# History branch with channels on partitions in one pipeline, and relative-position attention by row groups, in a twelve-stage decoder

### What does this kernel compute?

```python
x = _layernorm(src, ln1_g, ln1_b)
q, k, v = (x @ w).reshape(B, S, 16, 16)         # for wq, wk, wv
p = (pe @ wp).reshape(2 * S - 1, 16, 16)
ac = jnp.einsum('bihd,bjhd->bhij', q, k)
bd_full = jnp.einsum('bihd,phd->bhip', q, p)
rel = jnp.arange(S)[:, None] - jnp.arange(S)[None, :] + (S - 1)
bd = bd_full[:, :, jnp.arange(S)[:, None], rel]
att = jax.nn.softmax((ac + bd) * scale, axis=-1)
src = src + jnp.einsum('bhij,bjhd->bihd', att, v).reshape(B, S, D) @ wo
x2 = _layernorm(src, ln2_g, ln2_b)
```

```python
eh = _gelu(_ln(historical_data @ hist_W + hist_b, hist_ln_g, hist_ln_b))   # 361 x 512
aw = _gelu(eh @ ctx_W1 + ctx_b1) @ ctx_W2 + ctx_b2                         # 361 x 1
aw = jax.nn.softmax(aw, axis=1)
cc = jnp.sum(eh * aw, axis=1)                                              # 512
```

### What was edited?

Relative positions: the q projection, the loop of the position products and the call of the general attention go. `self_heads` takes the second layer norm with gain and shift, and position products: four parts for each batch, each of four products of 32 partitions with 199 columns, copied by DVE and ACT to a staging buffer, stored to HBM by halves of a batch and read back skewed. Twelve parts (three batches) stand ahead of the pipeline, the other twenty are interleaved with it. The mask's place in the fused add-and-maximum is taken by the positions.

History branch: the mean over channels is taken out of weights and bias ahead of the pipeline; the projection puts channels on partitions, so transposes go. The variance is a sum of squares (DVE squares, POOL adds, PE sums over partitions); the power runs on POOL, and PE spreads the result over all partitions. The logits come out of PE on all 128 partitions at once, with the column of weights repeated; softmax and weighted sum run on all partitions, the sum on DVE with an accumulator. All 8 batches are one software pipeline.

```diff
-def self_heads(nc, st, name, w, bias=None, mask=None, conv=None):
+def self_heads(nc, st, name, w, bias=None, mask=None, conv=None, xT=None, inner=None, between=None):
...
+        staged = sb("staged", [S, STAGED, H // 2, REL]) if between else None
+        bd = sb("bd", [S, 2, H, S]) if between else None
...
+            bd_stored, bd_loaded = (s.bd_stored0, s.bd_stored1, s.bd_stored2), (s.bd_loaded0, s.bd_loaded1)
+            bd_bank = lambda part: 2 * (part % 4) if part < 4 * AHEAD else 0
+            bd_tile = lambda part, i: st.ps[0:S, bd_bank(part) + i, 0:2 * REL]
+            staged_tile = lambda part, i: staged[:, part // 2 % STAGED, 4 * (part % 2) + 2 * i:4 * (part % 2) + 2 * i + 2, :].rearrange("q h r -> q (h r)")
...
+            def load(sp, j):
+                for unit in (2 * j, 2 * j + 1):
+                    sp.wait_ge(bd_stored[unit % STAGED], 16 * (unit // STAGED + 1))
+                if j >= 2:
+                    sp.wait_ge(s.masked_ready, G * (j - 1))
+                sp.dma_start(bd[:, j % 2], between.skewed(j)).then_inc(bd_loaded[j % 2], 16)
...
+                        for unit in (2 * j, 2 * j + 1):
+                            sp.wait_ge(s.bd_first_copied, 2 * unit + 2)
+                            sp.wait_ge(s.bd_second_copied, 2 * unit + 2)
+                            sp.dma_start(between.rows(j)[:, (unit % 2) * (H // 2):(unit % 2 + 1) * (H // 2), :], staged[:, unit % STAGED]).then_inc(bd_stored[unit % STAGED], 16)
+                        if j < 2:
+                            load(sp, j)
+                    for j in range(LOADED, B):
+                        load(sp, j)
...
+                def positions(part):
+                    j, q = divmod(part, 4)
+                    m = q // 2
+                    if part % (4 * HALF) == 0:
+                        pe.wait_ge(s.q_even_copied, KT * (j // HALF + 1))
+                        pe.wait_ge(s.q_odd_copied, KT * (j // HALF + 1))
+                    if part >= 4 * AHEAD:
+                        pe.wait_ge(s.masked_ready, G * (j - AHEAD) + 2)
+                        pe.wait_ge(s.bd_first_copied, part)
+                        pe.wait_ge(s.bd_second_copied, part)
+                    elif part >= 4:
+                        pe.wait_ge(s.bd_first_copied, part - 3)
+                        pe.wait_ge(s.bd_second_copied, part - 3)
+                    for par in range(2):
+                        for i in range(2):
+                            r = 2 * (q % 2) + i
+                            group = slice(SLOT * r, SLOT * (r + 1))
+                            last = pe.matmul(st.ps[0:S, bd_bank(part) + i, par * REL:(par + 1) * REL], q_pad[group, par, m, j, :], between.pT[group, m, :],
+                                             start=True, stop=True, tile_position=(SLOT * r, 0))
+                    last.then_inc(s.bd_ready, 1)
...
+                if between:
+                    pe.wait_ge(s.k_copied, KT)
+                    for part in range(4 * AHEAD):
+                        positions(part)
+                    pe.wait_ge(s.bd_first_copied, 4 * AHEAD)
+                    pe.wait_ge(s.bd_second_copied, 4 * AHEAD)
...
+                    more = between and j + AHEAD < B
+                    if more:
+                        positions(4 * (j + AHEAD))
+                    if 1 <= j <= B:
                         on_the_side("inv", j - 1)
+                    if more:
+                        positions(4 * (j + AHEAD) + 1)
                     if j < B:
                         if conv:
                             convolve(G * j + 2)
                         turn(G * j)
+                    if more:
+                        positions(4 * (j + AHEAD) + 2)
                     if j + 1 < B:
                         on_the_side("v", j + 1)
                     if j < KT:
                         on_the_side("k", 1, j)
+                    if more:
+                        positions(4 * (j + AHEAD) + 3)
...
+                def copy_positions(part):
+                    act.wait_ge(s.bd_ready, part + 1)
+                    wait_staged(act, part)
+                    act.activation(staged_tile(part, 1), bd_tile(part, 1), ACT.Copy).then_inc(s.bd_second_copied, 1)
...
+                def copy_positions(part):
+                    dve.wait_ge(s.bd_ready, part + 1)
+                    wait_staged(dve, part)
+                    dve.tensor_copy(staged_tile(part, 0), bd_tile(part, 0)).then_inc(s.bd_first_copied, 1)
...
+                    if between and r == 0:
+                        dve.wait_ge(bd_loaded[j % 2], 16 * (j // 2 + 1))
                     for n in range(G):
-                        last = dve.tensor_tensor_reduce(s_sb[:, g % 3, n, :], score_bank(r)[:, n, :], conv.mask if conv else mask, 1.0, -3 * MASKED,
+                        if between:
+                            add = bd[:, j % 2, head(r, n), :]
+                        else:
+                            add = conv.mask if conv else mask
+                        last = dve.tensor_tensor_reduce(s_sb[:, g % 3, n, :], score_bank(r)[:, n, :], add, 1.0, -3 * MASKED,
                                                         ALU.add, ALU.min, nmax[:, g % 3, n:n + 1])
...
-                with nc.Fori(0, B // TURN) as turn, stage_sems(nc, ["q_spread", "bd_ready", "bd_copied0", "bd_copied1", "bd_stored0",
-                                                                    "bd_stored1"], looped=True) as s, nc.Block() as block:
-                    pairs = H // 2
...
                     def _(pe):
-                        for n in range(TURN * pairs):
-                            j, g = divmod(n, pairs)
-                            if g == 0:
-                                pe.wait_ge(s.q_spread, (j + 1) * KT)
-                            if n >= 4:
-                                pe.wait_ge(s.bd_copied0 if n % 2 == 0 else s.bd_copied1, n // 2 - 1)
-                            for i in range(2):
-                                h = 2 * g + i
-                                last = pe.matmul(st.ps[0:S, n % 4, i * REL:(i + 1) * REL], q_pad[:, j % 2, h, :], pT[:, h // 8, :], start=True, stop=True)
-                            last.then_inc(s.bd_ready, 1)
...
-                rows = scratch[b, S - 1:S - 1 + S * (PITCH - 1)].rearrange("(i c) -> i c", c=PITCH - 1)
-                return rows[:, 0:H * ROW].rearrange("i (h r) -> i h r", r=ROW)[:, :, 0:S]
-            w = weights(st, "f5")
-            attention(nc, st, "l1f", H, 16, False, w, xT=x1T, inner=InnerNorm(st.w["f5g2"][0:S, :], st.w["f5s2"][0:S, :], x2T), bd=skewed, per_turn=B)
+                return bass.AP(tensor=scratch.tensor, offset=b * S * PITCH + S - 1, ap=[[PITCH - 1, S], [REL, H], [1, S]])
+            self_heads(nc, st, "l1f", weights(st, "f5"), xT=x2T, inner=InnerNorm(st.w["f5g2"][0:S, :], st.w["f5s2"][0:S, :], x2T),
+                       between=Between(pT=pT, rows=position_rows, skewed=skewed))
...
-            ctx_cur, ccT = sb2("hist_cur", [P, TURN, KT, KEYS]), sb2("ccT", [P, CT, B])
-            eh, ehT, g1T = sb2("eh", [KROWS, TURN, NT, C]), sb2("ehT", [P, TURN, CT, KEYS]), sb2("g1T", [P, TURN, KEYS])
-            hstats, hmv = sb2("hstats", [KROWS, NT, TURN, 6]), sb2("hmv", [KROWS, NT, TURN, 2])
-            hvar, hrstd = sb2("hvar", [KROWS, NT, TURN]), sb2("hrstd", [KROWS, NT, TURN])
-            aw, awmax, awsum, awinv = sb2("aw", [1, TURN, KEYS]), sb2("awmax", [1, TURN]), sb2("awsum", [1, TURN]), sb2("awinv", [1, TURN])
...
+            KEPT = 6
+            eh, sq = sb2("eh", [P, KEPT, CT, KEYS]), sb2("sq", [P, 2, CT, KEYS])
+            sq_sum, g1T, aw = sb2("sq_sum", [P, 2, KEYS]), sb2("g1T", [P, 2, KEYS]), sb2("aw", [P, 4, KEYS])
+            hvar, hrstd, rstd_wide = sb2("hvar", [KROWS, 2, NT]), sb2("hrstd", [KROWS, 2, NT]), sb2("rstd_wide", [KROWS, 2, NT, P])
...
             ZERO_ROWS = 100
...
-            with nc.Fori(0, B // TURN) as turn, stage_sems(nc, sems, looped=True) as s, nc.Block() as block:
-                bank = lambda j, i: 2 * j + i % 2
-                part = lambda j, t: eh[0:rows[t], j, t, :]
...
+                    def widen(n):
+                        pool.wait_ge(s.var_copied, n + 1)
+                        pool.tensor_tensor(hrstd[:, n % 2, :], hvar[:, n % 2, :], st.minus_half[0:KROWS, 0:1].to_broadcast([KROWS, NT]), ALU.pow).then_inc(s.rstd_done, 1)
+                        pool.wait_ge(s.rstd_done, n + 1)
+                        if n >= 2:
+                            pool.wait_ge(s.rstd_spread, n - 1)
+                        pool.tensor_copy(rstd_wide[:, n % 2], hrstd[:, n % 2, :].unsqueeze(2).to_broadcast([KROWS, NT, P])).then_inc(s.rstd_widened, 1)
+                    pool.memset(ones[:], 1.0).then_inc(s.ones_set, 1)
                     pool.memset(zeros[:], 0.0).then_inc(s.zeros_set, 1)
+                    for n in range(B + 1):
+                        if n < B:
+                            pool.wait_ge(s.squared, 2 * n + 1)
```

(183 more changed lines are left out.)

277 lines of the change are left out of this document (94 added, 183 removed).

### Where does the old version spend its time?

One profiled execution on the slowest core, in us unless ns is written; L12 is line 12 of the kernel. 1 busy time (PEld: TensorE's weight loads), 2 busy tenths in 40 slices (PEclk: granted clock), 3 DMA queues, 4 the chain that ended last, 5 costly groups with the idle time before them and its releaser, 6 DMA issues. The chain is left out here.

```text
span 2753.6 us, 43435 instructions
## 1 busy us (share of the span) xinstructions
PE 2334.3 (85%) x15392; PEld 1864.6 (68%) x15392; DVE 1540.1 (56%) x3310; ACT 1138.2 (41%) x3111; POOL 516.5 (19%) x715
## 2 busy tenths in 40 slices
PE   5799556669999966979787787979997999799997
PEld 3566322247777755879775336869995566599997
DVE  4566649984444432755556453545654556555555
ACT  5566345534334422623211233434332466455553
POOL 0200119961000023300133111000003222100000
PEclk9899779999999978979888888979997999799999
DMA  2000122210000034234200004422210000233332
GB/s 105 9 2 2 37 83 72 71 51 5 1 1 1 1 96 110 48 106 150 97 1 16 0 1 111 120 73 94 98 41 32 5 8 4 64 109 109 109 104 64
DMA packets 57520, 152.12 MB, mean 55 GB/s; under 512 B 16983, under 2 KB 31931, under 8 KB 55304
## 3 DMA queue, kind: packets, MB, share of 16 engines
q1 hardware_dynamic: 57356, 149.99, 17.4%
HBM read 138.48 MB, written 11.50 MB: 54 GB/s over the span
## 5 line engine op out<-in xcount | busy, mean ns | idle before, releaser
L2302 PE MATMUL ps<-l1a_zc,tables_sb 128*128 128x400 f32 x256 | 107.6, 553 | 96.3 <-POOL l1a_zc L2231 60.3
L2302 PEld LDWEIGHTS ps<-l1a_zc,tables_sb 128*128 128x128 f32 x256 | 46.9, 200 | 157.0 <-POOL l1a_zc L2231 88.5
L1799 ACT ACTIVATE l1x_probs<-ps,l1x_nmax 100x361 f32<-100x361 f32 x128 | 70.8, 558 | 189.1 <-DVE l1x_nmax L1881 189.1
L2242 POOL TENSOR_TENSOR l1a_dbx<-l1a_dx,l1a_rows 128x400 f32<-128x400 f32 x128 | 129.9, 1045 | 7.0 <-DMA l1a_rows<-l1a_rows_spilled 4.9
L2650 DVE TENSOR_TENSOR l3f_act_out<-l3f_act_out,l3f_gates 128x800 f32<-128x800 f32 x80 | 79.4, 992 | 81.9 <-ACT l3f_act_out L2606 81.9
L2654 DVE TENSOR_TENSOR l3f_hg_low<-l3f_act_out,l3f_hg_high 128x800 fp32r<-128x800 f32 x80 | 79.4, 993 | 62.9 <-ACT l3f_hg_high L2612 62.9
L2606 ACT ACTIVATE l3f_act_out<-ps,l3f_biases 128x800 f32<-128x800 f32 x80 | 74.4, 930 | 91.8 <-PE ps L2495 91.8
L2494 PE MATMUL ps<-l3f_x_high,l3f_w_high 128*128 128x400 f32 x320 | 111.4, 348 | 0.0
L2493 PE MATMUL ps<-l3f_x_high,l3f_w_low 128*128 128x400 f32 x320 | 110.7, 346 | 0.5 <-DVE l3f_w_low L2584 0.5
L2495 PE MATMUL ps<-l3f_x_low,l3f_w_high 128*128 128x400 f32 x320 | 110.8, 346 | 0.0
L2494 PE MATMUL ps<-l3f_hg_high,l3f_w_high 128*128 128x400 f32 x320 | 110.2, 344 | 0.0
(11 more groups left out here) (666 smaller groups left out, 6641.5 us busy)
## 6 DMA issues: line engine op xcount, KB each, us to landing
l3f_landing<-l_ffn_units SPq DMA_DIRECT2D x40, 513.0 KB, 3.4
l3f_gates<-l3f_gates SPq DMA_DIRECT2D x40, 400.0 KB, 3.5
l2x_a_taps<-l2x_taps_spread SPq DMA_DIRECT2D x8, 1912.5 KB
l2f_landing<-l_ffn_units SPq DMA_DIRECT2D x17, 771.0 KB, 4.3
l1a_rows<-l1a_rows_spilled SPq DMA_DIRECT2D x32, 400.0 KB, 3.2
l1f_gates<-l1f_gates SPq DMA_DIRECT2D x16, 800.0 KB, 4.2
l1f_positions<-l1f_bd SPq DMA_DIRECT2D x16, 621.9 KB
l1f_landing<-l_ffn_units SPq DMA_DIRECT2D x16, 512.0 KB, 3.5
```

The source lines that it names most:

```text
L2242: pool.tensor_tensor(dbx[:, n % BUFS, :], dx[:, j, m, :], rows[:, g % RING, 0, :], ALU.mult).then_inc(s.dbx_ready, 1)
L2302: pe.matmul(y_bank(m), st.ident, zc[:, n % DONE, :], start=(i == 0), stop=(i == NS - 1)).then_inc(s.sum_done, 1)
```

### How long did it take before?

| | |
|---|---|
| time, median of three | 2757.68 us (2756.59 to 2758.4) |
| the profiled execution's own time | 2755.74 us |
| its span in the profile | 2753.6 us |
| PE busy (matmuls) | 2334.3 us, 85% |
| DVE busy | 1540.1 us, 56% |
| ACT busy | 1138.2 us, 41% |
| POOL busy | 516.5 us, 19% |
| mean granted TensorE clock | 0.915 of full speed |

### What happened to the run time?

The kernel now needs 3.2% less time.

| | before | after |
|---|---|---|
| time, median | 2758.04 us (2756.59 to 2761.78) | 2668.99 us (2666.08 to 2672.64) |
| ratio | | 0.9676, 95% interval 0.9659 to 0.9693 |
| span of the profiled execution | 2753.6 us | 2669.3 us |
| mean granted TensorE clock | 0.915 | 0.903 |

The kernel is 89 us faster. The forecast was 2621 us, range 2590 to 2660: the direction was right, the size missed by 48 us.

What follows compares the result with a forecast made beforehand. In both stages no engine was taken as the limit: engines wait for each other in turns. Savings of 82 us (relative positions) and 55 us (history branch) sum to 137 us: 2757.7 minus 137 is 2621 us, range 2590 to 2660.

Steps and rivals of the forecast that it cites:

- the history branch: History branch stage: 160 us for two turns of four batches was to become 105 us, saving 55 us.
- a chain of waits between the engines: History branch: a loop from copy through square, variance, power, spreading, normalise and Gelu to next copy, 8.5 to 10 us.
- Its price of a product, 0.48 us: History branch: 12 PE matmuls of 361 columns per batch at 0.48 us; with the rest PE about 8 us.
- the 7 us for centring the weights: History branch: 7 us for centring the weights, beside 10 us a batch and 18 us of drain, in the 105 us.
- The relative-position attention: Relative-position stage: 207 us for q projection, position pass and attention was to become 125 us, saving 82 us.
- barrier and projections: Relative-position stage: 12 us of the 125 us estimated for barrier and projections.
- 12 parts in front and the first load: Relative-position stage: 11 us for the 12 parts in front and 3 us of waiting for the first load.
- eight batches: Relative-position loop: five batches at 11.5 us (9 us as in the first stage and four parts), three at 9.5 us.
- tail with gain and shift: Relative-position stage: a 13 us tail with gain and shift; the first stage's tail takes 12 us.
- the forecast's 0.7 us of PE a part: Position parts of the relative-position stage: one part costs PE about 0.7 us, DVE 0.57 us and ACT 0.50 us.
- The borrowed pace: Relative-position loop: 9 us a batch as in the first stage, whose 8 batches take 72 us.
- The rival that the prediction named: Both pipelines without overlap, about 22 us a batch; stages 225 and 200 us, time about 2815 us; slower given 0.03.

### Why was the prediction wrong in size and right in direction?

A part below is a quarter of a batch's position products: four products of TensorE with 32 rows and 199 columns, and two copies of 100 x 398 elements, one by VectorE and one by ScalarE. A batch has four parts; 12 of the 32 parts stand ahead of the loop over batches, 20 inside it.

**The main cause of the gain is the history branch.** Expected was 160 us falling to 105 us, 55 us saved; it fell to 101 us. With this branch alone put back, the kernel took 2728.47 us instead of 2668.99 us, so it is worth 59 of the 89 us. With channels on partitions the transposes, the one-partition softmax and the second turn are gone, PE is busy 85 instead of 126 us, and all batches are one pipeline: in its middle PE was busy 57.3 of 60 us, and a batch took 9.2 us.

The total held better than its steps. The forecast let a chain of waits between the engines set 10 us a batch and put PE at about 8 us; measured, PE set the pace. Its price of a product, 0.48 us, was the mean of one record, but a product is two overlapping records: 0.65 us by the same group of the kernel before (20.9 us for 32 products), 0.63 us in the new pipeline. And the 7 us for centring the weights were 3 us before the first projection (1462.0 to 1464.8 us), while 25 us and not 18 us remained behind the last batch's own 9.2 us. That these came to 101 instead of 105 us is partly luck.

**The relative-position attention failed**: 125 us were expected behind the first norm, 174 us were measured, so it saved 33 us in the trace (30 us in time) and not 82 us. The terms, expected and measured:

| term | expected | measured |
|---|---|---|
| barrier and projections | 12 us | 9.5 us |
| 12 parts in front and the first load | 14 us | 23.5 us |
| eight batches | 86 us | 125.5 us |
| tail with gain and shift | 13 us | 15.5 us |

**The step that failed is the eight batches**: 9 us for a batch, as in the first stage, and 2.5 us for its four parts. Both prices were too low, and TensorE shows it. It has the same 712 matmul records in the first stage and in the new loop, and the parts' 160 on top:

| TensorE in the eight batches | first stage | new loop |
|---|---|---|
| the 712 records of both | 54.3 us | 74.2 us |
| the parts' products | | 26.8 us |
| idle | 19.4 us | 23.8 us |
| sum | 73.7 us | 124.8 us |

- **The parts' products cost 27 us and not 12.5 us.** No row of the kernel before stood behind the forecast's 0.7 us of PE a part, and the sum took even less, 2.5 us for four. Measured were 1.34 us a part: 0.92 us at 2.4 GHz and 1.65 us at 1.2 GHz. The copies took the 0.57 and 0.50 us assumed, and VectorE waited 32 us in the loop for the parts' products.
- **The borrowed pace cost 20 us.** The first stage ran at a granted clock of 0.95; the new loop ran at 0.69, so about 60% of its time at 1.2 GHz, and the same products took 20 us more. That the clock is a cause and no mere companion was tried: extra products, 14.6 us of pure extra work, raised it to 0.88 and took the batches from 125 to 112 us and the time to 2657.63 us. All other products together then took 78 us instead of 101 us. So the low clock had cost over 20 us, of which 13 us are left as a gain once the extra work is paid. Without parts in the loop the same extra products took the batches from 82 to 75 us.
- **Waiting by itself cost little.** With all 32 parts ahead of the loop the batches took 82 us instead of 125 us. Of the 43 us, 5 us are a q projection that this run moved out too; TensorE was busy 39 us less and idle 4 us less. With products and copies of the parts both cut to 16 columns, and the extra products in place, the batches took 108 us, against 75 us with the extra products and the parts out of the loop. Of those 33 us, 12 us are the narrow products (0.61 us a part), 5 us the q projection, 13 us other products at a clock of 0.82 instead of 0.98, and 3.5 us idle time of TensorE.
- **Left open is why the clock fell.** The parts share two PSUM banks with the scores, and the code uses all eight, so a part's products wait for both copies of the part before and the next scores wait for the last copies: 10 us of TensorE's idle time stand before these products (5.7 and 4.3 us). Such waits may be what lowered the clock, and then they cost more than their own length; no run changed the waits alone. Between 1044 and 1052 us TensorE was busy 2.4 and 2.7 of 4 us, and fell to 1.2 GHz; between 1056 and 1064 us it was busy 3.7 of each 4 us, and rose. The Trainium skill (TensorE: Matmul & The Clock Gate, Part 1: The HAM clock gate) says that half speed is the default and that activity releases it. The rise behind 3.7 us of 4 agrees; but the first stage kept 2.4 GHz through stretches busy 2.4 and 2.7 us of 4, so these rows don't say what tips it.
- **The low clock also hid savings.** With the parts' products cut to 16 of 199 columns they took 15.1 instead of 26.8 us, but the clock went from 0.69 to 0.63, the other products rose from 74.2 to 80.7 us, and the batches took 122 us and the kernel 2668.15 us (a single run). So that result doesn't show that the columns cost nothing.
- **The front was held by stores.** Six stores of 622 KB share three staging buffers, and the copies waited 14 us for them. With five buffers the batches started 11 us earlier, and the kernel took 2662.05 us: 7 us less; VectorE then waited 5 us for the first load. With all 32 parts in front the front was 60 us, with 33 us of VectorE waiting for stores, which is why that order gained only 6 us in all. Part of it is the order in the queue: the third store was issued at 1012.4 us, though its data were ready by 1005 us, behind a load that waited for the first two stores to land. That order was not varied.

The rival that the prediction named, both pipelines without overlap at 22 us a batch, didn't come: a batch took 10 to 21 us in the attention, and the whole history branch 101 us. The range of 2590 to 2660 us allowed 39 us for all of this, and one term alone was off by 39.5 us.

The first stage, whose code path is unchanged, took 4.5 us longer in the profiled execution: its clock was 0.88 instead of 0.95, and 0.83 to 0.93 in the other runs. That all of these lie below the one profile of before is seen, and its cause is not.

### What carries over to other kernels?

Work that is slotted into a tuned pipeline is priced on the busiest engine, by what a group costs when it stands alone between other work (here 0.92 us at the full clock and 1.65 us at half) and not by its rate back to back (0.49 us). A pace borrowed from another stage includes that stage's granted clock; the same products took 54 us there and 74 us here. When an experiment takes work off TensorE, read the granted clock beside the time: a stretch that stays as long may hide a saving. To price a product from a group of records, divide the group's busy time by the number of products, since a product can be two overlapping records. And when a run moves work to test a cause, check what else moved with it.

### What did the runs show of the hardware?

- Useless products can pay: two to four 128x256 products in each batch raised the granted clock from 0.69 to 0.88 (with parts in the loop) and from 0.79 to 0.98 (without), and shortened the batches by 13 and 7 us.
- None of the pauses between 1043 and 1052 us, ahead of the fall to 1.2 GHz, was longer than 1.3 us, as the rows of PE in that stretch show. But pauses of that length don't always bring the fall: in the first stage before, PE paused 1.27 us ahead of 40.1 us and again ahead of 49.6 us, and the clock stayed at 2.4 GHz, as the stretches of 4 us around them show (length, PE busy, count, clock, DMA share, GB/s).

```profile
1045.60 0.96 PE L1387 MATMUL ps<-l1f_kT,l1f_q_pad 32*100 32x100 f32 x32 [1.24 <-DVE l1f_staged L1580]
1046.49 0.89 PE L1411 MATMUL ps<-tables_sb,l1f_probs 100*100 100x100 f32 x8
1047.73 0.52 PE L1411 MATMUL ps<-tables_sb,l1f_probs 100*100 100x100 f32 x4 [0.34 <-ACT l1f_probsT L1526]
1049.51 0.89 PE L1423 MATMUL ps<-l1f_probsT,l1f_vals 100*32 100x100 f32 x32 [1.26 <-issue]
1050.34 1.35 PE L1367 MATMUL ps<-l1f_pT,l1f_q_pad 32*100 32x199 f32 x8
```

```profile
38.00:42.00 4.00, 2.38 (x44) 1.00 0.02 4
42.00:46.00 4.00, 3.40 (x40) 1.00 0.00 0
46.00:50.00 4.00, 2.73 (x47) 1.00 0.00 0
```

- The price of the same four 32-row products depends on company: ten parts back to back in the front took 4.9 us, 0.49 us each, while one alone between other work took 0.92 us at 2.4 GHz and 1.65 us at 1.2 GHz. Cut from 199 to 16 columns, one alone still took 0.53 and 0.85 us.
